# Token stage of an 8-core float32 model kernel: biases as rows of the products, stores on two engines

## The reference, cut to what the change touches

The model is a chain: token features, an attention with LoRA, a quantised feed-forward, a second attention, and then six layers of local attention and feed-forward. Only the token features are touched here. B is 8, S is 256, the vocabulary V is 28 words, PCA is 20 and D is 256.

## Time and profile before

| what | value |
|---|---|
| timed executions | median 653.27 us (633.59 to 659.34, 3 runs) |
| the profiled execution's own time | 632.58 us |
| its span on the slowest core (core 1) | 630.8 us |
| spans of the 8 cores | 617.9 (core 7) to 630.8 us (core 1) |
| mean granted TensorE clock, core 1 / core 3 / core 7 | 0.956 / 0.932 / 0.975 |
| span of core 3 | 628.6 us |
| busy share PE / DVE / ACT / POOL | 94% / 61% / 50% / 27% |
| chain that ended last, by engine | PE 88%, DVE 5%, ACT 2%, DMA 1% |

### The profile page before, as it was taken

The page is one execution under the profiler, slowest core; times in us unless marked ns, Lnnn a source line. Parts: engine busy times, 40 slices in busy tenths (PEclk is TensorE's granted clock), DMA queues, the critical chain, the costliest instruction groups (busy, mean ns, idle before and its releaser), DMA issues.

```text
span 630.8 us, 11915 instructions; the slowest of 8 cores (617.9 to 630.8 us)
## 1 busy us (share of the span) xinstructions
PE 595.6 (94%) x4312; PEld 443.9 (70%) x4312; DVE 382.6 (61%) x1271; ACT 318.0 (50%) x941; POOL 171.1 (27%) x206
## 2 busy tenths in 40 slices
PE   6899999998879988899999999999999999999997
PEld 2457787765755655468965996698669857985797
DVE  3237686144426553796389638954895589458943
ACT  1213244132115553388448844884588358736872
POOL 1003222000010000572057105711561256125500
PEclk9997697688989998999999999999999999999999
DMA  6970000000033000134331533052406240704000
GB/s 152 325 234 3 2 0 2 0 1 0 1 100 168 1 1 1 44 126 174 121 136 25 203 92 142 18 218 76 144 18 225 70 142 18 265 21 143 18 19 17
DMA packets 17577, 54.65 MB, mean 87 GB/s; under 512 B 11191, under 2 KB 12991, under 8 KB 14959
## 3 DMA queue, kind: packets, MB, share of 16 engines
q1 hardware_dynamic: 17519, 53.89, 25.7%
HBM read 50.48 MB, written 0.26 MB: 80 GB/s over the span
## 4 chain that ended last, share of the span: by engine, by line
PE 88%; DVE 5%; ACT 2%; issue 1%; POOL 1%; SPq 1%; DMA 1%; DVEq 0%; POOLq 0%; ACTq 0%
PE lay_proj_ps L894 5%; PE lay_proj_ps L906 5%; PE lay_turn_ps L1021 4%; PE lay_val_ps L967 4%; PE lay_score_ps L933 4%; PE lay_turn_ps L917 4%; PE lay_pt_ps L947 4%; PE lay_proj_ps L980 4%; PE lay_acc_ps L980 4%; PE lay_acc_ps L894 3%; PE lay_score_ps L894 3%; PE lay_proj_ps L1021 3%; PE lay_acc_ps L1029 3%; PE lay_proj_ps L1029 3%; PE attn_probs_t_ps L118 2%; PE start_lora_ps L1487 2%
## 5 line engine op out<-in xcount | busy, mean ns | idle before, releaser
L1284 POOL TENSOR_TENSOR lay_rnorm<-lay_rnorm,expo 128x8 f32<-128x8 f32 x48 | 86.0, 1791 | 4.0
L1087 ACT ACTIVATE lay_probs<-lay_probs,lay_neg_max 128x128 f32<-128x128 f32 x192 | 74.4, 396 | 1.7 <-DVE lay_neg_max L1159 1.7
L1159 DVE CUSTOM_DVE_ANT_0 lay_probs<-lay_score_ps,local_mask,lay_rnorm 128x128 f32<-128x128 f32 x192 | 54.8, 345 | 5.4 <-PE lay_score_ps L933 5.4
L230 POOL TENSOR_TENSOR tower_norm_rstd<-tower_norm_var,expo 128x2 f32<-128x2 f32 x5 | 3.5, 700 | 170.6 <-DVE tower_norm_var L225 119.0
L1288 POOL TENSOR_TENSOR lay_qk<-lay_qk,lay_rnorm 128x256 f32<-128x256 f32 x48 | 32.0, 667 | 54.5 <-DVE lay_qk L1205 53.3
L1183 DVE TENSOR_REDUCE lay_ssq<-lay_sq 128x8 f32<-128x512 f32 x48 | 32.6, 680 | 17.5 <-ACT lay_sq L1070 17.5
L1087 ACT ACTIVATION_READ_ACCUMULATOR lay_probs<-lay_probs,lay_neg_max 128x1 f32 x192 | 37.3, 194 | 0.0
L1167 DVE TENSOR_TENSOR lay_probs<-lay_probs,lay_inv_sum 128x512 f32<-128x512 f32 x48 | 34.3, 714 | 1.6
L1298 POOL TENSOR_TENSOR lay_rstd<-lay_var,expo 128x1 f32<-128x1 f32 x12 | 6.6, 550 | 103.3 <-DVE lay_var L1220 103.3
L917 PEld LDWEIGHTS lay_turn_ps<-ident,lay_qk 128*128 128x128 f32 x192 | 22.6, 141 | 16.9 <-issue 13.4
L894 PE MATMUL lay_proj_ps<-att,xr 128*128 128x512 f32 x72 | 33.9, 592 | 0.0
(11 more groups left out here) (267 smaller groups left out, 1425.6 us busy)
## 6 DMA issues: line engine op xcount, KB each, us to landing
att<-in_w SPq DMA_DIRECT2D x5, 3072.0 KB, 12.6
w_ff<-in_w_ff SPq DMA_DIRECT2D x6, 2176.0 KB, 7.7
att<-in_w SPq DMA_DIRECT2D x5, 1024.0 KB, 5.7
tower_l<-in_l_w SPq DMA_DIRECT2D x1, 4096.0 KB, 29.5
att<-in_w SPq DMA_DIRECT2D x1, 4096.0 KB, 14.1
lay_v_shift<-lay_v_sb SPq DMA_DIRECT2D x24, 128.0 KB, 2.3
tower_raw<-in_w_quant SPq DMA_DIRECT2D x1, 2240.0 KB, 18.3
tower_spare<-in_l_w SPq DMA_DIRECT2D x1, 2048.0 KB, 10.6
```

The lines of the kernel that those rows point to most:

```text
L1087: act.activation(probs[:, b % SLOTS, u, j, :], probs[:, b % SLOTS, u, j, :], ACT.Exp, bias=neg_max[:, b % SLOTS, u, j:j + 1], scale=-1.0, ...
L1159: dve.tensor_tensor_reduce(probs[:, b % SLOTS, u, j, :], score_ps[:, j, u * P:(u + 1) * P], mask[:, t, :], rnorm[:, g, t, head:head + 1], ...
L1284: pool.tensor_tensor(rnorm[:, g, t, :], rnorm[:, g, t, :], expo[:, :], ALU.pow).then_inc(rnorm_ready.sem, 1)
```

```diff
--- before.py
+++ after.py
@@ -1349,29 +1349,27 @@
 
 
     ph = Stage(nc, "tok")
-    LOW_ROWS, ROWS = 32, 32 + V
+    LOW_ROWS, ROWS, PROJ = 32, 32 + V, PCA + 1
     ids, iota = ph.sb("ids", [ROWS, S], I32), ph.sb("iota", [ROWS, 1])
     features = ph.sb("features", [ROWS, S])
     mask_i = ph.sb("mask_i", [ROWS, S], I32)
     mask = ph.sb("mask", [ROWS, S + 2])
     length = ph.sb("length", [ROWS, S])
     masked = ph.sb("masked", [ROWS, S + 2])
-    emb_t, pca_t = ph.sb("emb_t", [P, KD, ROWS]), ph.sb("pca_t", [PCA, ROWS])
-    proj_t, fus = ph.sb("proj_t", [P, KD, PCA]), ph.sb("fus", [P, 2 * KD, D])
-    proj_b, fus_b = ph.sb("proj_b", [P, KD]), ph.sb("fus_b", [P, KD])
-    projected, table, bias = ph.sb("projected", [PCA, D]), ph.sb("table", [ROWS, D]), ph.sb("bias", [P, KD])
-    small_ps, out_ps = ph.psum("small_ps", [P, 3, BANK]), ph.psum("out_ps", [P, KD, S])
+    emb_t, pca_t = ph.sb("emb_t", [P, KD, ROWS]), ph.sb("pca_t", [PROJ + 1, ROWS])
+    proj_t, fus = ph.sb("proj_t", [P, KD, PROJ]), ph.sb("fus", [P, 2 * KD, D])
+    projected, table, primer = ph.sb("projected", [PROJ + 1, D]), ph.sb("table", [ROWS, D]), ph.sb("primer", [P, KD])
+    small_ps, out_ps = ph.psum("small_ps", [P, 2, BANK]), ph.psum("out_ps", [P, KD, BANK])
     got, zeroed, loaded = ph.sem("got"), ph.sem("zeroed"), ph.sem("loaded")
-    proj_full, proj_kept, bias_full, table_full, table_kept = (
-        ph.sem(n) for n in ("proj_full", "proj_kept", "bias_full", "table_full", "table_kept"))
+    proj_full, proj_kept, table_full, table_kept = (ph.sem(n) for n in ("proj_full", "proj_kept", "table_full", "table_kept"))
     masks, lengths, one_hot = (ph.sem(n) for n in ("masks", "lengths", "one_hot"))
-    step, windowed, fused, stored, warmed = (ph.sem(n) for n in ("step", "windowed", "fused", "stored", "warmed"))
+    step, windowed, fused, stored = (ph.sem(n) for n in ("step", "windowed", "fused", "stored"))
     low = slice(LOW_ROWS, ROWS)
     firsts = [(ids[:, :], dram["x"].unsqueeze(0).broadcast_to([ROWS, S])), (iota[:, :], dram["iota"]),
               (mask_i[:, :], dram["mask"].unsqueeze(0).broadcast_to([ROWS, S]))]
     tables = [(fus[:, :, :], dram["fus_w"].rearrange("(k p) n -> p k n", p=P)), (proj_t[:, :, :], dram["proj_t"]),
               (emb_t[:, :, :], dram["emb_t"]), (pca_t[:, :], dram["pca_t"]),
-              (proj_b[:, :], dram["proj_b"]), (fus_b[:, :], dram["fus_b"])]
+              (projected[PROJ:PROJ + 1, :], dram["fus_b"].unsqueeze(0))]
 
     @ph.sync
     def _(sp):
@@ -1413,44 +1411,36 @@
         dve.tensor_tensor(features[low, :], features[low, :], masked[low, 2:S + 2], ALU.add).then_inc(step, 1)
         dve.wait_ge(step, 5)
         dve.tensor_tensor(features[low, :], features[low, :], length[low, :], ALU.mult).then_inc(windowed, 1)
+        dve.wait_ge(fused, 2)
+        dve.tensor_copy(tokens(dst, 1), out_ps[:, 1, 0:S]).then_inc(stored, 1)
 
     @ph.tensor
     def _(pe):
         begin(pe, after)
         pe.wait_ge(loaded, 16 * len(tables))
         for k in range(KD):
-            mm = pe.matmul(small_ps[0:PCA, 0, 0:D], proj_t[:, k, :], fus[:, KD + k, :], start=(k == 0), stop=(k == KD - 1))
+            mm = pe.matmul(small_ps[0:PROJ, 0, 0:D], proj_t[:, k, :], fus[:, KD + k, :], start=(k == 0), stop=(k == KD - 1))
         mm.then_inc(proj_full, 1)
         for k in range(KD):
             pe.matmul(small_ps[0:ROWS, 1, 0:D], emb_t[:, k, :], fus[:, k, :], start=(k == 0), stop=False)
-        for m in range(KD):
-            for k in range(KD):
-                mm = pe.matmul(small_ps[:, 2, m:m + 1], fus[:, KD + k, m * P:(m + 1) * P], proj_b[:, k:k + 1], start=(k == 0), stop=(k == KD - 1))
-        mm.then_inc(bias_full, 1)
         pe.wait_ge(proj_kept, 1)
         pe.matmul(small_ps[0:ROWS, 1, 0:D], pca_t[:, :], projected[:, :], start=False, stop=True).then_inc(table_full, 1)
         pe.wait_ge(table_kept, 1)
         pe.wait_ge(windowed, 1)
         for m in range(KD):
-            mm = pe.matmul(out_ps[:, m, :], table[:, m * P:(m + 1) * P], features[:, :], start=True, stop=True)
-        mm.then_inc(fused, 1)
+            pe.matmul(out_ps[:, m, 0:S], table[:, m * P:(m + 1) * P], features[:, :], start=True, stop=True).then_inc(fused, 1)
 
     @ph.scalar
     def _(act):
         begin(act, after)
-        act.activation(bias[:, :], consts_zero[:, :], ACT.Copy).then_inc(warmed, 1)
+        act.activation(primer[:, :], consts_zero[:, :], ACT.Copy)
         act.wait_ge(proj_full, 1)
-        act.activation(projected[:, :], small_ps[0:PCA, 0, 0:D], ACT.Copy).then_inc(proj_kept, 1)
-        act.wait_ge(warmed, 1)
-        act.wait_ge(bias_full, 1)
-        for m in range(KD):
-            act.activation(bias[:, m:m + 1], small_ps[:, 2, m:m + 1], ACT.Identity, bias=fus_b[:, m:m + 1])
+        act.activation(projected[0:PROJ, :], small_ps[0:PROJ, 0, 0:D], ACT.Copy).then_inc(proj_kept, 1)
         act.wait_ge(table_full, 1)
         act.activation(table[:, :], small_ps[0:ROWS, 1, 0:D], ACT.Copy).then_inc(table_kept, 1)
-        act.wait_ge(table_kept, 1)
         act.wait_ge(fused, 1)
-        for m in range(KD):
-            act.activation(tokens(dst, m), out_ps[:, m, :], ACT.Identity, bias=bias[:, m:m + 1]).then_inc(stored, 1)
+        act.activation(tokens(dst, 0), out_ps[:, 0, 0:S], ACT.Copy).then_inc(stored, 1)
+
     ph.done = [(stored, KD)]
     return ph.free()
 
@@ -2060,9 +2050,10 @@
     a = {
         "w": packed(x["L1_ffn_Wqkv"], x["L1_ffn_Wo"]), "w_ff": packed(W1, padded(x["L1_ffn_W2"], 1, FT * P)),
         "emb_t": packed(np.concatenate([x["L0_tok_emb"].T, np.zeros((D, 32), np.float32)], 1)).reshape(P, KD, 32 + V),
-        "pca_t": np.concatenate([np.zeros((PCA, 32), np.float32), x["L0_tok_pca_lookup"].T], 1),
-        "proj_t": packed(x["L0_tok_proj_w"].T).reshape(P, KD, PCA), "fus_w": x["L0_tok_fus_w"],
-        "proj_b": by_partition(x["L0_tok_proj_b"]), "fus_b": by_partition(x["L0_tok_fus_b"]), "tok_g": by_partition(x["L0_tok_ln_g"]), "tok_b": by_partition(x["L0_tok_ln_b"]),
+        "pca_t": np.concatenate([np.concatenate([np.zeros((PCA, 32), np.float32), x["L0_tok_pca_lookup"].T], 1),
+                                 np.repeat(np.arange(32 + V)[None] < 32, 2, 0).astype(np.float32)], 0),
+        "proj_t": packed(np.concatenate([x["L0_tok_proj_w"].T, x["L0_tok_proj_b"][:, None]], 1)).reshape(P, KD, PCA + 1), "fus_w": x["L0_tok_fus_w"],
+        "fus_b": x["L0_tok_fus_b"], "tok_g": by_partition(x["L0_tok_ln_g"]), "tok_b": by_partition(x["L0_tok_ln_b"]),
         "l0_w": packed(np.concatenate([spread(x[f"L0_attn_w{c}"].T) for c in "qkv"], 1), spread(x["L0_attn_wo"]).T),
         "l0_a_in": np.stack([x[f"L0_attn_a{c}"] for c in "qkv"], 1),
         "l0_b_in": np.concatenate([spread(x[f"L0_attn_b{c}"].T) for c in "qkv"], 1),
```

## The result

The changed kernel took 623.2 to 625.9 us (4 executions, mean 624.4), the kernel before 631.3 to 635.0 us (3 executions): the ratio is 0.9858, with a 95% interval of 0.9813 to 0.9903. The median over all executions is 645.43 us (9 runs) against 653.68 us (10 runs).

A forecast was written before the change was run, and what follows sets the result against it. The prediction took TensorE's chain, starting when the last table load lands, as the limit in the first 20 us. Savings of 1.80 + 0.47 + 0.5 = 2.8 us took 632.58 to 629.8 us; it predicted 630 us, between 626 and 654 us.

The forecast's parts named there:

- The bias products: Token stage, TensorE's chain: the eight bias instructions leave it and the PCA product moves up by the whole 1.80 us.
- The stores: End of the token stage: two engines overlap the stores, 0.84 us become one VectorE pass of 0.37 us, saving 0.47 us.
- The loads: Start of the token stage: one load fewer is issued, so the tables land 0.5 us earlier.
- The stages behind: After the token stage: later stages move up with it, their loads being in long before needed; no term in the sum.
- the way to a worse end: Granted clock: a denser start brings the slowest core from 0.956 to 0.932, losing 5.6 us, for a time of 635.4 us.

## Why the prediction was right in direction and wrong in size

**The main cause.** The time fell by 1.4% (ratio 0.9858, interval 0.9813 to 0.9903), about 9 us. Removing the bias products and sharing the stores made the token stage 2.3 us shorter. The largest part came behind it: the earlier end of that stage moved the start of the first attention to places between the switches of TensorE's clock at which that attention, with unchanged code, takes 77.5 to 78.3 us instead of 85.6 to 86.0 us. Before, five of eight profiled cores had the long form; after none had, with six in the short form and the other two at 81.6 and 83.7 us. In the mean of the eight cores this was 4.31 us of 7.18 us, and 2.10 us lay in the token stage and the norms. Between the slowest cores it was 4.42 us of 9.39 us; 2.27 us were the direct gain, 2.06 us an early rise of the clock in the token stage that only the slowest core after had, and 1.01 us an earlier start, less 0.37 us in the rest.

All 56 core profiles taken (seven kernels) lie on one staircase. The distance is that from the attention's first product to the rise of the clock behind it; the last column is the time within the attention at the lower clock, 0.50:

| distance, us | cores | attention, us | at the lower clock, us |
|---|---|---|---|
| 2.98 to 3.16 | 4 | 83.6 to 83.7 | 44.0 to 44.1 |
| 3.35 to 4.46 | 28 | 77.5 to 78.3 | 30.7 to 31.8 |
| 4.50 to 5.14 | 6 | 81.3 to 81.6 | 37.0 to 37.2 |
| 5.34 to 5.94 | 14 | 85.5 to 86.1 | 48.0 to 48.6 |
| 5.95 to 6.04 | 4 | 89.2 to 89.3 | 55.1 to 55.2 |

From the shortest step to the longest the time at the lower clock grows by about 24 us and the attention by about 12 us. The kernel before had distances of 4.31 to 5.77 us, the changed one 3.03 to 4.95 us. Behind the long form stands a clock at 0.50 for 17.07 us in the middle of the attention, behind the short one for 6.83 us. Five tests agree on the attention. With the eight bias instructions put back alone the kernel took 633.8 us, as before the change, with 81.4 to 89.3 us in the attention. With both stores put back on ScalarE alone it took 623.3 us, with 77.6 to 78.3 us on all eight cores. With a delay of 1.5 us ahead of the attention and the token stage left as changed it took 631.3 us, with 85.5 us or more in the attention on all eight cores. With a delay of 3.4 us the attention was short again (77.7 to 78.0 us on five of eight). And the kernel before with a delay of 1.5 us had the short form on seven of eight cores, and its cores 0 to 3 took 617.7 to 622.8 us instead of 625.7 to 630.8 us. The delays change no load and no product.

The Trainium skill, "TensorE: Matmul & The Clock Gate", section "What's actually happening", says that the gate is released by the activity of TensorE, that its window runs free, and that it does not start anew with a kernel. The traces agree: on the eight cores of one execution the same program met its rise at eight distances, 3.03 to 4.95 us. The same section puts the penalty of the ramp at under 1% of a typical kernel's span. The staircase is more than one ramp, as it comes from falls of the clock in the middle of the kernel: it spans 77.5 to 89.3 us, 11.8 us or 1.9% of 621 us.

**The bias products: right.** The prediction took 1.80 us for them, all on the chain, because the projection was ready before the embedding products ended. Put back, they cost 1.79 us up to the attention on cores without an early rise.

**The stores: right in size, and in part by luck.** The forecast had 0.47 us, all from overlap on a second engine. The whole direct gain was 2.27 us, which is the 1.80 us and the 0.47 us. But with both stores put back on ScalarE as plain copies only 0.23 us were lost. The other half came with the copies themselves, which have no bias and read from two PSUM banks (0.67 us for two, where two with a bias out of one bank took 0.84 us); the two causes were not separated. The forecast had no such term, and its one VectorE pass was set at 0.37 us where it took 0.42 us.

**The loads: not settled.** The tables were forecast to land 0.5 us earlier, for one load less. The first table product began at 8.40 to 10.08 us before (mean 9.32) and 8.32 to 10.64 us after (mean 9.19): 0.13 us, and cores of one execution differ by more than 1.6 us in it. Over all seven profiles the mean is 9.65 us in the two with the old loads and 9.19 us in the five with the new ones, 0.45 us, but single executions with the same loads differ in their means by as much (9.32 and 9.97 us; 8.91 to 9.50 us). So the term is neither shown nor refuted.

**The stages behind: the step that failed.** The forecast let the later stages move up with the token stage and took their durations for fixed, a term of nothing in its sum. The first attention's duration depends on when it starts: it fell by 4.31 us in the mean. So the forecast had 2.8 us, or 0.4%, where 9 us were measured.

The forecast did name the clock as the way to a worse end, a loss of 5.6 us read from the 10 us between the cores' spans and their mean clocks; but it priced only the loss, and the mean clock does not order the cores. Core 3, at 0.932, was 2.2 us shorter than core 1, at 0.956, and the slowest core after the change had 0.942 and was 9.4 us shorter than core 1. A part of these differences is none of the clock: a stretch without a record counts as 1.00, and cores 2, 3, 4 and 6 have a record of 30.72 us at 0.50 where cores 0, 1, 5 and 7 have none, though their products there are as slow; this alone makes 0.024 of a span of 628 us.

The 10 us between cores at the same instructions were the sign that the start within the clock's pattern was worth several times the change, both ways. The risk was not one-sided: five of eight cores already stood on a bad step.

**The range.** It reached from 626 to 654 us. The median over all executions, 645.43 us, lies in it, the 623.2 to 625.9 us lie below its lower end. That the time would stay within 2%, to which the forecast gave a chance of 0.92, came true, with 1.4% instead of its 0.4%. The lower end allowed 4 us beyond the forecast and should have allowed the 8 us between the steps of the attention.

**What stays open.** Why the distances fell as they did was not isolated. The early rise of the clock in the token stage, on four of eight cores in both kernels, takes 2.0 to 2.4 us off and moves the start of the attention itself, so the two are tied. Each variant had its own range of distances, and this explains the duration of the attention, but the shift of 2.3 us does not by itself say which range comes out. Nor is the slowest of eight cores foretold in each case: with delays, the two executions that gave the time had no trace and one or two cores at 632.8 to 635.9 us: the changed kernel with the delay of 3.4 us took 637.7 us, the kernel before with 1.5 us took 634.6 us, no less than without. So the steps of the attention are shown, and the time of the slowest core is explained by them only where there is a trace.

## What to carry to other kernels

When cores with the same program differ by 1% or more in their spans, cut each core's trace at the same marks: a stretch whose duration comes in steps (here 77.6, 81.5, 83.7, 86.0, 89.3 us) may be governed by the clock's pattern, which its time at the lower clock then shows (here 31, 37, 44, 48, 55 us), and a small change ahead of it may gain or lose a step's worth. Judge such a change by its direct effect on cores in like condition, here 2.27 us, and check the rest with a plain delay of similar size: if a delay makes the kernel before faster, or the changed one much slower, the gain is one of alignment and may be lost at the next edit. One thing to try is to keep TensorE from running dry in the stretch ahead of the fall (5.33 us busy of 6.83 us here, waiting for VectorE); that was not tried, and no run shows that the fall comes from it.

## What the runs showed of the hardware

- The granted clock before the first clock record of a trace reads 1.00 and is not the clock: on core 2 of the changed kernel, without a record before 45 us, the four instructions of the layer norm's first product took 2.07 us in a stretch shown as 1.00, and on core 4 they took 1.15 us at the upper level. Ahead of the first record the durations of like products tell the level.
- A clock that fell in the attention stayed down for 6.83, 17.07, 27.30 or 30.72 us on different cores, and PE was shown busy in every microsecond of it (6.83 of 6.83, 17.07 of 17.07, 27.30 of 27.30, 30.72 of 30.72 us).
- Distances that differ by a few hundredths of a microsecond gave different steps: 4.46 us went with 78.3 us and 4.50 us with 81.35 us; 5.94 us with 86.1 us and 5.95 us with 89.2 us.
- Two ScalarE writes of 128 x 256 elements from PSUM took 0.67 us as plain copies out of two banks and 0.84 us with a bias column out of one bank.
